# Attention opening and router order in a mixture-of-experts and attention kernel on eight cores

## The chip, the cores and the metric

The kernel runs on the eight cores of one Trainium2 chip (two dies of four), without any transfer between cores. A core has TensorE (PE), VectorE (DVE), ScalarE (ACT), GpSimd (POOL) and SyncE (SP, which only issues transfers here). The metric is device time in microseconds of the slowest core, of which less is better.

## The reference, cut to what matters

```python
x = x + 0.5 * ffn(layernorm(x))       # x: (2, 1024, 128)
x = x + attn(layernorm(x))
x = x + 0.5 * ffn(layernorm(x))       # layernorm: mean, variance + 1e-5, no weights

def ffn(x):                           # 4 experts, 2 taken per token
    logits = x @ wr + br
    gates = softmax(top_k(logits, 2))
    y = gelu(x @ w1[e] + b1[e]) @ w2[e] + b2[e]          # H = 512
    c = gelu(b1[e]) @ w2[e] + b2[e]; c_sum = sum of c over e
    return sum over taken e of gate * (y - c[e] + c_sum)

def attn(x):
    probs = softmax(x @ x.T / sqrt(128))
    vac = sum of probs below 0.01
    sparse = probs at or above 0.01, divided by (their sum + 1e-9)
    return sparse @ x + 0.01 * (vac * row sums of W)
```

## The kernel before, in words

Each core holds one batch of 1024 tokens as eight tiles of 128 (its own 256 tokens are tiles 0 and 1). It computes the first feed-forward layer for all eight tiles, since attention needs them as keys, and the attention and the second layer for its own two tiles.

Every engine runs an order written out by hand; semaphores tie them together. The first layer has 32 units (an expert, some 128-row slices of H, and 512 or 256 tokens). On TensorE `up(u)` makes x @ w1 in three fp32r products (high and low halves of x and w1), and `down(u)` makes h @ w2, three units behind (LAG = 3), in one fp32 product for units in DIRECT and for the row shares, else in three. Hidden values stand in four PSUM banks (`h_ps`). ScalarE computes the gelus, VectorE `split(u)` the low halves of h (L975), GpSimd the low halves of w1 and w2 (L796, L801). Units group into shares, one per expert and chunk. Shares 0 to 6 come out transposed (y_ps, columns are tokens), are gated by VectorE (`gate`, L989), summed in y_sum and turned back by `back` (L510); BACK_FIRST is for chunk 0, BACK_BASE for chunk 1. Shares 7 and 8 (expert 3 of chunk 1, units 28 to 31) and the four of the core's own tokens (9 to 12) come out by rows (`rows_down`, L426) and are added to X by `residual_by_rows` (L1026). The constant `y_shift = c_sum - c[e]` (made by `constant_columns` at VectorE's turn u = 10) enters a row share through TensorE: `shift_rows` (L418) starts each tile's accumulation with a transpose of y_shift's column.

A layernorm is bn_stats (L855) and bn_aggr (L860), an add of epsilon (L864) and the normalise (L870) on VectorE, with the power -0.5 on GpSimd in between (L814). In the opening, x comes in three parts (tiles 0 and 1; 2 and 3; 4 to 7), w1 of expert 0 in two halves, with b1 between them on ScalarE's queue (L726, L729). ScalarE rounds them (`w1_first_hi`, `x_hi`, both L641), VectorE makes the remainders (L885, L879). VectorE then normalises tiles 4 to 7 and computes router 0 (`router_rank`, `router_choice`), whose gates go through DRAM to be broadcast. GpSimd waits for that router before w2_lo of experts 0 and 1. The units that first use a part of x wait for it (unit 0, unit 2, unit 8).

The attention's keys come in three parts: tiles 0 to 3, tiles 4 and 5, tiles 6 and 7 (END). Each is normalised, transposed (`normed_T`, L534), copied (`aT_copy`), multiplied for both own tiles q (`scores`, L542), and goes through `exp` (L715), which also sums. `threshold`, `keep` (L1071) and `attention_sums` are VectorE's; `kept_T` (L549), `attend` (L559) TensorE's. `attend(q, 0)` waits for all six exps. Then the own tiles' norms, `x_T` (L478), and the second layer's units 32 to 39 follow; the first three are made tile by tile (`own_ups`, L406).

## Time and profile before

| | us |
|---|---|
| median of three runs | 93.92 |
| lowest and highest | 93.47, 95.16 |
| the profiled execution's own time | 93.13 |
| its span, slowest core (core 2) | 91.3 |
| spans of the eight cores | 90.3 to 91.3 |
| busy in the span: TensorE, VectorE, ScalarE, GpSimd | 85.1, 62.7, 57.3, 20.8 |

The span goes from the first to the last instruction of the slowest core; the execution's own time has 1.8 us more around it. Times in rows are microseconds from that core's start.

### The profile page before, as it was taken

How to read it: one execution, taken by the hardware profiler on the slowest of the kernel's cores; microseconds unless marked ns; L12 is line 12 of the kernel's file. 1: busy time of each engine (PE TensorE's matmuls, PEld its weight loads, DVE VectorE, ACT ScalarE, POOL GpSimd, SP SyncE). 2: the span in 40 equal slices, each digit the busy share in tenths (PEclk: the TensorE clock that was granted, in tenths of full speed). 3: DMA queues.
4: the chain of work that ended last, by engine and by line, in shares of the span. 5: the costliest groups of instructions: out<-in, count | busy, mean ns of one | idle time of the engine just before them, and what ended most of it. 6: DMA issues, size and time to landing. Idle time of an engine off the chain costs nothing.

```text
span 91.3 us, 1545 instructions; the slowest of 8 cores (90.3 to 91.3 us)
## 1 busy us (share of the span) xinstructions
PE 85.1 (93%) x497; PEld 71.3 (78%) x497; DVE 62.7 (69%) x210; ACT 57.3 (63%) x123; POOL 20.8 (23%) x33
## 2 busy tenths in 40 slices
PE   3999999979999999999999999997979989999990
PEld 3756898846868888888888999972649969999980
DVE  2185549987979997979987979879299662620141
ACT  0614998655789668687696747527765776974300
POOL 5033370560000096655050004044000220000000
PEclk9999999999999999999999999999999999999999
DMA  1989930000920003910000000000000000000001
GB/s 40 210 186 297 304 143 4 0 11 18 344 104 0 0 11 111 305 43 0 0 0 7 0 0 0 0 0 4 0 0 7 0 0 0 0 0 7 0 0 57
DMA packets 2863, 5.05 MB, mean 55 GB/s; under 512 B 680, under 2 KB 1576, under 8 KB 2600
## 3 DMA queue, kind: packets, MB, share of 16 engines
q1 hardware_dynamic: 2136, 4.56, 16.2%
q10 hardware_dynamic: 720, 0.41, 1.9%
q8 instruction: 4, 0.07, 0.3%
q14 instruction: 3, 0.02, 0.1%
HBM read 4.80 MB, written 0.16 MB: 54 GB/s over the span
## 4 chain that ended last, share of the span: by engine, by line
PE 79%; DMA 7%; DVE 6%; issue 2%; ACT 1%; ACTq 1%; DVEq 0%
PE y_ps L426 10%; PE h_ps L389 9%; PE h_ps L392 9%; PE h_ps L386 9%; DMA w_raw<-data 7%; PE y_ps L465 6%; PE y_ps L462 6%; PE y_ps L467 6%; PE y_ps L466 6%; PE h_ps L406 3%; PE y_ps L559 2%; PE prep_ps L559 2%; PE h_ps L549 2%; DVE X L1026 2%; DVE att_stats L855 1%
## 5 line engine op out<-in xcount | busy, mean ns | idle before, releaser
L975 DVE TENSOR_TENSOR h_lo<-h_ps,h_hi 128x512 fp32r<-128x512 f32 x22 | 15.1, 686 | 3.1 <-ACT h_ps L664 2.8
L660 ACT ACTIVATE h_hi<-h_ps,b_col 128x512 fp32r<-128x512 f32 x17 | 11.7, 689 | 7.3 <-PE h_ps L392 6.6
L664 ACT ACTIVATE h_full<-h_ps,b_col 128x256 f32<-128x256 f32 (+1 forms) x28 | 12.2, 496 | 5.2 <-PE h_ps L392 5.2
L386 PE MATMUL h_ps<-xT_hi,w_hi 128*128 128x512 f32 (+1 forms) x40 | 15.4, 385 | 0.0
L664 ACT ACTIVATE h_ps<-h_ps,b_col 128x512 f32<-128x512 f32 x22 | 14.4, 656 | 0.8 <-PE h_ps L392 0.8
L389 PE MATMUL h_ps<-xT_hi,w_lo 128*128 128x512 f32 (+1 forms) x40 | 14.0, 350 | 0.1
L392 PE MATMUL h_ps<-xT_lo,w_hi 128*128 128x512 f32 (+1 forms) x40 | 14.1, 352 | 0.0
L426 PE MATMUL y_ps<-w_raw,h_full 128*128 128x128 f32 x88 | 11.3, 275 | 0.0
L426 PEld LDWEIGHTS y_ps<-w_raw,h_full 128*128 128x128 f32 x88 | 10.5, 191 | 0.0
L465 PE MATMUL y_ps<-h_hi,w_lo 128*128 128x512 f32 x22 | 8.9, 407 | 0.6 <-issue 0.6
L386 PEld LDWEIGHTS h_ps<-xT_hi,w_hi 128*128 128x128 f32 x40 | 7.5, 188 | 2.1 <-issue 0.5
L389 PEld LDWEIGHTS h_ps<-xT_hi,w_lo 128*128 128x128 f32 x40 | 7.5, 188 | 1.8 <-issue 0.5
L467 PE MATMUL y_ps<-h_hi,w_hi 128*128 128x512 f32 x22 | 8.7, 394 | 0.0
L466 PE MATMUL y_ps<-h_lo,w_hi 128*128 128x512 f32 x22 | 8.7, 393 | 0.0
L392 PEld LDWEIGHTS h_ps<-xT_lo,w_hi 128*128 128x128 f32 x40 | 7.5, 188 | 1.2 <-DVE xT_lo L879 0.2
L1026 DVE SCALAR_TENSOR_TENSOR X<-y_ps,row_gates,X 128x128 f32<-128x128 f32 x11 | 3.5, 347 | 7.2 <-PE y_ps L426 7.1
L796 POOL TENSOR_TENSOR w_lo<-w_raw,w_hi 128x512 fp32r<-128x512 f32 x3 | 3.9, 1297 | 16.1 <-DVE y_sum L989 12.3
L814 POOL TENSOR_TENSOR ffn_rstd<-ffn_var_eps,neg_half 128x2 f32<-128x2 f32 (+2 forms) x5 | 3.6, 724 | 15.1 <-DVE ffn_var_eps L864 15.1
L566 PE MATMUL h_ps<-warm 128*128 128x512 f32 x13 | 5.6, 601 | 1.5 <-DVE warm L1110 1.5
L462 PE MATMUL y_ps<-h_full,w_raw 128*128 128x256 f32 (+1 forms) x20 | 6.1, 421 | 0.0
L814 POOL TENSOR_TENSOR att_rstd<-att_var_eps,neg_half 128x1 f32<-128x1 f32 (+2 forms) x4 | 3.0, 750 | 13.6 <-DVE att_var_eps L864 13.6
L801 POOL TENSOR_TENSOR w_lo<-w_raw,w_hi 128x512 fp32r<-128x512 f32 x4 | 5.1, 1295 | 3.8 <-DVE tanh_in L941 3.5
(151 smaller groups left out, 163.2 us busy)
## 6 DMA issues: line engine op xcount, KB each, us to landing
gate_all<-gate_dram SPq DMA_DIRECT2D x2, 1024.0 KB, 6.1
w_raw<-data SPq DMA_DIRECT2D x7, 256.0 KB, 7.8
X<-data SPq DMA_DIRECT2D x2, 128.0 KB, 3.5
w_raw<-data ACTq DMA_DIRECT2D x2, 128.0 KB, 5.3
X<-data SPq DMA_DIRECT2D x1, 256.0 KB, 8.6
const_in<-data ACTq DMA_DIRECT2D x1, 70.0 KB, 7.7
y<-X ACTq DMA_DIRECT2D x1, 64.0 KB, 1.6
y<-X SPq DMA_DIRECT2D x1, 64.0 KB, 1.6
```

Of the source, the lines that this page charges most:

```text
L386: mm(ps, hi, hi_x, start=True, stop=False)
L389: mm(ps, lo, hi_x, start=False, stop=False)
L392: last = mm(ps, hi, lo_x, start=False, stop=True)
L426: last = mm(rows_ps(share, t), h_full[:, u % NBUF, i * n + t * P:i * n + (t + 1) * P], w2_raw[:, k, :], start=False, stop=(k % HT == HT - ...
L462: last = mm(ps, w2_raw[:, k, :], h_full[:, b, cols], start=start, stop=stop)
L465: mm(ps, w2_lo[:, k, :], hi, start=start, stop=False)
L466: mm(ps, w2_hi[:, k, :], lo, start=False, stop=False)
L467: last = mm(ps, w2_hi[:, k, :], hi, start=False, stop=stop)
L660: nc.scalar.activation(h_hi[:, b, cols], h_ps[:, b, cols], ACT.Gelu, bias=b1_col[:, k:k + 1])
L664: last = nc.scalar.activation(full[:, b, cols], h_ps[:, b, cols], ACT.Gelu, bias=b1_col[:, k:k + 1])
L814: gp.tensor_tensor(norm.rstd[:, t], norm.var_eps[:, t], neg_half[:, t], ALU.pow).then_inc(norm.rstd_done, 1)
L975: ve.tensor_tensor(h_lo[:, b, :], h_ps[:, b, :], h_hi[:, b, :], ALU.subtract).then_inc(h_lo_done, 1)
```

## The change

- Opening: b1 and the second half of expert 0's w1 come in one load. ScalarE rounds that half ahead of x's first part, VectorE makes its remainder ahead of the first part's.
- Epsilon is no longer added by an instruction: the statistics tile gets a third group of constants (count and mean 0, sum LN_EPS * D), set once by four memsets, so that bn_aggr's variance holds it.
- Router 0 goes ahead of the norms of tiles 4 to 7 on VectorE; their transposes go behind `up(6)`; GpSimd waits for the norms.
- `shift_rows` goes. `shift_broadcast` transposes the four columns of y_shift once at u = 12, ScalarE copies them to SBUF, and VectorE adds gate * shift to X: four adds (`add_shift`) at u = 18, 19, 21, 22 for tiles 4 to 7 and eight after the own router.
- Attention: `back(BACK_BASE)` goes between the two tiles of unit 29, its residual ahead of share 7's; tiles 4 and 5 are normalised on ScalarE; scores, exps and copies are reordered; the small sums are made for each own tile by itself, the first tile's ahead of the last keep.
- Waits for h_used in `gelu` and `split` are dropped.

The diff, without renamed operands, the new tiles and semaphores, the removed body of `attention_sums`, and edits that only follow from these:

```diff
@@ -22,7 +22,7 @@
-BLOCKS = [("x0", 256), ("w1_first0", 256), ("x1", 256), ("b1", 16), ("w1_first1", 256), ("w1_1", 512), ("w2_0", 512),
+BLOCKS = [("x0", 256), ("w1_first0", 256), ("x1", 256), ("w1_first1_b1", 272), ("w1_1", 512), ("w2_0", 512),
@@ -301,11 +314,16 @@
-        SCORE_ORDER = [(0, q) for q in range(OT)] + [(c, q) for q in range(OT) for c in range(1, NPART)]
+        SCORE_ORDER = [(c, q) for c in range(NPART) for q in range(OT)]
+        EXP_ORDER = [(0, 0), (0, 1), (1, 0), (END, 0), (1, 1), (END, 1)]
...
+        def exp_count(c, q):
...
+            return EXP_ORDER.index((c, q)) + 1
@@ -403,20 +421,21 @@
-            def shift_rows(share):
...
-                _, e, _, n, _ = SHARES[share]
+            def shift_broadcast():
...
+                pe.wait_ge(c_step, 3)
+                for e in range(E):
+                    last = mm(prep_ps[:, e * P:(e + 1) * P], y_shift[:, e:e + 1].to_broadcast([P, P]), ident[:],
+                              start=True, stop=True, is_transpose=True)
+                last.then_inc(shift_ps, 1)
...
+            def rows_bank_free(share):
...
-                pe.wait_ge(c_step, 3)
-                if share == LAST_ROW_SHARE:
-                    pe.wait_ge(h_gelu, FFN1_UNITS)
-                for t in range(n // P):
-                    mm(rows_ps(share, t), y_shift[:, e:e + 1].to_broadcast([P, P]), ident[:],
-                       start=(t == 0 or share in (LAST_ROW_SHARE, LAST_SHARE)), stop=False, is_transpose=True)
@@ -576,23 +600,29 @@
             up(2)
             for u in range(END_UNITS[0]):
-                if u == 3:
-                    x_T(OWN_PART - 1)
                 if u == 1:
                     router_logits(0)
                 if u + LAG < FFN1_UNITS:
                     up(u + LAG)
+                if u == 3:
+                    x_T(OWN_PART - 1)
                 if u == 6:
                     router_logits(1)
                 if u == 9:
                     b1_shares()
+                if u == 12:
+                    shift_broadcast()
                 if u == 26:
                     back(BACK_FIRST, 0)
-                down(u)
-
-
+                if u < BACK_UNIT:
+                    down(u)
+
+            pe.wait_ge(h_gelu, BACK_UNIT + 1)
+            rows_down(BACK_UNIT, range(OT - 1))
             back(BACK_BASE, 1)
-            shift_rows(LAST_ROW_SHARE)
+            rows_down(BACK_UNIT, range(OT - 1, OT))
+
+            rows_bank_free(LAST_ROW_SHARE)
             pe.wait_ge(h_gelu, FFN1_UNITS)
             for u in END_UNITS:
                 rows_down(u, range(OT - 1))
@@ -603,9 +633,11 @@
                 scores(c, q)
             normed_T(1)
             W_row_sums()
+            for q in range(OT):
+                scores(1, q)
             normed_T(END)
-            for c, q in SCORE_ORDER[OT:]:
-                scores(c, q)
+            for q in range(OT):
+                scores(END, q)
             kept_T(0, 0)
             kept_T(0, 1)
             attend(0, 0)
@@ -652,8 +684,8 @@
-                wait(act, h_used, u - NBUF + 1)
@@ -696,15 +728,23 @@
-                copy(w1_hi[:, 0, cols], w1_raw[:, 0, cols]).then_inc(w1_hi_done, 1)
...
             def w1_split_hi(e):
...
+            def normalise_part1():
...
+                act.wait_ge(nmr_done, 1)
+                first, n = PARTS[1]
+                for t in range(first, first + n):
+                    nc.scalar.activation(aN[:, t, :], X[:, t, :], ACT.Identity, bias=neg_mean_rstd[:, t - first:t - first + 1],
+                                         scale=att_norm.rstd[:, t:t + 1]).then_inc(part1_done, 1)
@@ -722,23 +762,22 @@
             def load_w1_first(half):
-                cols = slice(half * H // 2, (half + 1) * H // 2)
-                act.dma_start(w1_raw[:, 0, cols], block_of(f"w1_first{half}")).then_inc(w1_first_in[half], 16)
+                name = ("w1_first0", "w1_first1_b1")[half]
+                cols = (slice(0, H // 2), slice(H // 2, H + K))[half]
+                act.dma_start(w1_in_sb[:, cols], block_of(name)).then_inc(w1_first_in[half], 16)
             load_w1_first(0)
-            act.dma_start(b1_col[:], block_of("b1")).then_inc(b1_in, 16)
             load_w1_first(1)
             act.dma_start(const_in[:], block_of("consts")).then_inc(consts_in, 16)
...
             w1_first_hi(0)
+            w1_first_hi(1)
             x_hi(0)
-            w1_first_hi(1)
             x_hi(1)
-            act.wait_ge(b1_in, 16)
             gelu(0)
             w1_split_hi(1)
             gelu(1)
@@ -757,18 +796,26 @@
                     w2_split_hi(2)
                 if u == 9:
                     tanh(1)
+                if u == 12:
+                    act.wait_ge(shift_ps, 1)
+                    copy(shift_all[:].rearrange("p e d -> p (e d)"), prep_ps[:]).then_inc(shift_done, 1)
             load_exp_table()
             aT_copy(0)
-            for c, q in SCORE_ORDER[:OT]:
-                exp(c, q)
+            normalise_part1()
+            exp(0, 0)
             aT_copy(1)
+            exp(0, 1)
             aT_copy(END)
-            for c, q in SCORE_ORDER[OT:]:
-                exp(c, q)
-            for q in range(OT):
-                for i in range(len(PIECES[q])):
-                    keptT_copy(q, i)
+            exp(1, 0)
+            exp(END, 0)
+            exp(1, 1)
+            keptT_copy(0, 0)
+            exp(END, 1)
+            for i in range(1, len(PIECES[0])):
+                keptT_copy(0, i)
+            for i in range(len(PIECES[1])):
+                keptT_copy(1, i)
@@ -829,7 +876,7 @@
-            pool.wait_ge(router, router_ops(1) - 1)
+            pool.wait_ge(ffn_norm.y_done, NT)
@@ -852,23 +899,26 @@
                 for t in range(first, first + n):
...
-            def norm_var(norm, part, first, n, tiles_before):
...
+            def norm_var(norm, first, n, tiles_before):
...
-                dve.wait_ge(norm.var_done, part)
-                tiles = slice(first, first + n)
-                ve.tensor_scalar(norm.var_eps[:, tiles], norm.mean_var[:, tiles, 1], LN_EPS, None,
-                                 ALU.add).then_inc(norm.eps_done, 1)
...
+            def shift_of_norm():
...
+                dve.wait_ge(att_norm.rstd_done, 2)
+                first, n = PARTS[1]
+                ve.scalar_tensor_tensor(out=neg_mean_rstd[:], in0=att_norm.mean_var[:, first:first + n, 0], scalar=-1.0,
+                                        in1=att_norm.rstd[:, first:first + n], op0=ALU.mult, op1=ALU.mult).then_inc(nmr_done, 1)
@@ -968,7 +1018,6 @@
-                wait(dve, h_used, u - NBUF + 1)
@@ -997,6 +1046,15 @@
+            def add_shift(e, tile, row, count):
...
+                if count == 1:
+                    dve.wait_ge(shift_done, 1)
+                wait(dve, shift_added, count - (OT if tile < OT else NT))
+                xt = X[:, tile, :]
+                ve.scalar_tensor_tensor(out=xt, in0=shift_all[:, e, :], scalar=row_gates[:, row, e:e + 1], in1=xt,
+                                        op0=ALU.mult, op1=ALU.add).then_inc(shift_added, 1)
@@ -1072,31 +1132,36 @@
-            def attention_sums():
...
+            def full_sum(q):
...
+                one = slice(q, q + 1)
+                ve.tensor_tensor(Z[:, one], Z_part[:, q, END:END + 1], Z_early[:, one], ALU.add).then_inc(att_small[q], 1)
+                dve.wait_ge(att_small[q], 1)
+                ve.reciprocal(inv_Z[:, one], Z[:, one]).then_inc(att_small[q], 1)
...
+            def kept_sums(q):
...
+                one = slice(q, q + 1)
+                dve.wait_ge(kept_done, piece_count(q, len(PIECES[q]) - 1))
+                ve.tensor_reduce(kept_sum[:, one], kept_part[:, q, 0:len(PIECES[q])], AX.X, ALU.add).then_inc(att_small[q], 1)
+                dve.wait_ge(att_small[q], 3)
+                ve.tensor_tensor(vac[:, one], Z[:, one], kept_sum[:, one], ALU.subtract).then_inc(att_small[q], 1)
+                ve.scalar_tensor_tensor(out=den[:, one], in0=Z[:, one], scalar=SUM_EPS, in1=kept_sum[:, one],
+                                        op0=ALU.mult, op1=ALU.add).then_inc(att_small[q], 1)
+                dve.wait_ge(att_small[q], 4)
+                ve.tensor_tensor(vac_share[:, one], vac[:, one], inv_Z[:, one], ALU.mult).then_inc(att_small[q], 1)
+                dve.wait_ge(att_small[q], 5)
+                ve.reciprocal(inv_den[:, one], den[:, one]).then_inc(att_small[q], 1)
             def attention_vacuum(q):
...
+                dve.wait_ge(att_small[q], 6)
...
             def attention_out(q):
...
+                dve.wait_ge(att_small[q], 7)
@@ -1105,24 +1170,29 @@
+            for norm in (ffn_norm, att_norm):
+                ve.memset(norm.stats[:, :, 6:8], 0.0).then_inc(eps_group, 1)
+                ve.memset(norm.stats[:, :, 8:9], LN_EPS * D).then_inc(eps_group, 1)
...
+            dve.wait_ge(eps_group, 4)
...
+            w1_first_lo(1)
...
-            w1_first_lo(1)
@@ -1130,9 +1200,9 @@
             ve.tensor_tensor(wr_parts[:, E:2 * E], wr_raw, wr_parts[:, 0:E], ALU.subtract).then_inc(wr_done, 1)
             part_stats(2)
             dve.wait_ge(before_done, E - 1)
-            normalise(ffn_norm, ffn_normed, 3, *X_PARTS[2])
             router_rank(0)
             router_choice(0)
+            normalise(ffn_norm, ffn_normed, 3, *X_PARTS[2])
             for u in range(FFN1_UNITS):
                 if u == 2:
@@ -1157,13 +1227,17 @@
                 if u == 18:
...
+                    dve.wait_ge(row_gates_done, 1)
+                if u in (18, 19, 21, 22):
+                    i = (18, 19, 21, 22).index(u)
+                    add_shift(E - 1, NT // 2 + i, i, i + 1)
...
                 if u == 28:
@@ -1176,40 +1250,43 @@
-                if u == 30:
-                    normalise(att_norm, aN, 1, *PARTS[0])
...
+            normalise(att_norm, aN, 1, *PARTS[0])
+            dve.wait_ge(shift_added, GT)
+            residual(*CHUNKS[LAST], BACK_BASE)
+            dve.wait_ge(resid_done, BACK_BASE)
...
-            residual(*CHUNKS[LAST], BACK_BASE)
-            dve.wait_ge(resid_done, BACK_BASE)
...
             for t in range(OT):
...
-            for c in range(1, len(ATT_NORMS)):
+                if t == 0:
+                    shift_of_norm()
...
+            for c in range(2, len(ATT_NORMS)):
...
-            for q in range(OT):
-                if q == 0:
-                    threshold(0)
-                for i in range(len(PIECES[q])):
-                    keep(q, i)
-                    if q == 0 and i == 0:
-                        early_sum(1)
-                    if q == 0 and i == 1:
-                        threshold(1)
-            attention_sums()
-            for q in range(OT):
-                attention_vacuum(q)
+            threshold(0)
+            keep(0, 0)
+            keep(0, 1)
+            early_sum(1)
+            keep(0, 2)
+            threshold(1)
+            full_sum(0)
+            keep(1, 0)
+            kept_sums(0)
+            attention_vacuum(0)
+            keep(1, 1)
...
+            full_sum(1)
+            kept_sums(1)
+            attention_vacuum(1)
@@ -1219,6 +1296,10 @@
+            dve.wait_ge(row_gates_done, 2)
+            for e in range(E):
+                for t in range(OT):
+                    add_shift(e, t, t, GT + OT * e + t + 1)
```

## Rows read from the trace of the kernel before

**Rows 1.** Cores: span, mean granted TensorE clock.

```profile
core 2: 91.3 us, clock 1.000
core 3: 91.0 us, clock 0.998
```

**Rows 2.** Stretches of core 2: length, busy by engine, PEclk, DMA share, GB/s.

```profile
40.00:44.00 4.00, 4.00 (x19) 3.26 (x18) 3.93 (x7) 2.98 (x6) 1.30 (x1) 1.00 0.00 0
...
48.00:52.00 4.00, 4.00 (x23) 3.39 (x22) 3.41 (x6) 2.97 (x6) 0.00 (x0) 1.00 0.02 4
```

**Rows 3.** DMA: packets, MB, share by queue, 3 to 4 us; b1's issue.

```profile
q1 hardware_dynamic: 160, 0.18, 140.1%
q10 hardware_dynamic: 165, 0.03, 18.7%
...
b_col<-data ACTq DMA_DIRECT2D x1, 8.0 KB, 3.8
```

**Rows 4.** ScalarE in order of time: core 2, then core 1.

```profile
1.19 0.46 ACTq L729 DMA_DIRECT2D b_col<-data  x1
...
7.11 0.39 ACT L641 ACTIVATE xT_hi<-prep_ps 128x256 fp32r<-128x256 f32 x1 [2.10 <-PE prep_ps L478]
8.46 0.42 ACT L641 ACTIVATE w_hi<-w_raw 128x256 fp32r<-128x256 f32 x1 [0.96 <-DMA w_raw<-data]
...
7.14 0.42 ACT L641 ACTIVATE w_hi<-w_raw 128x256 fp32r<-128x256 f32 x1 [0.15 <-DMA w_raw<-data]
```

**Rows 5.** TensorE in order of time, core 2, 0 to 24 us.

```profile
10.08 0.28 PE L386 MATMUL h_ps<-xT_hi,w_hi 128*128 128x256 f32 x1
...
19.75 0.47 PE L465 MATMUL y_ps<-h_hi,w_lo 128*128 128x512 f32 x1 [0.56 <-issue]
```

**Rows 6.** The same of core 3.

```profile
19.44 0.47 PE L465 MATMUL y_ps<-h_hi,w_lo 128*128 128x512 f32 x1 [0.31 <-issue]
```

**Rows 7.** VectorE, then GpSimd in order of time, core 2.

```profile
13.77 1.11 DVE L870 TENSOR_SCALAR ffn_normed<-X,ffn_mean_var,ffn_rstd 128x128 f32<-128x128 f32 x4 [1.20 <-POOL ffn_rstd L814]
14.80 0.17 DVE L913 TENSOR_TENSOR logits_lo<-prep_ps,const_in 128x16 f32<-128x16 f32 x1
...
17.12 2.53 POOL L801 TENSOR_TENSOR w_lo<-w_raw,w_hi 128x512 fp32r<-128x512 f32 x2 [3.46 <-DVE tanh_in L941]
```

**Rows 8.** TensorE in order of time, 75 us on.

```profile
75.48 0.38 PE L418 MATMUL y_ps<-ident,y_shift 128*128 128x128 f32 x2
75.70 1.06 PE L426 MATMUL y_ps<-w_raw,h_full 128*128 128x128 f32 x8
```

**Rows 9.** VectorE in order of time, 49 us on.

```profile
57.95 0.61 DVE L1026 SCALAR_TENSOR_TENSOR X<-y_ps,row_gates,X 128x128 f32<-128x128 f32 x2 [0.19 <-PE y_ps L426]
```

**Rows 10.** TensorE, ScalarE, VectorE in order of time, attention's opening.

```profile
60.62 1.94 PE L542 MATMUL h_ps<-aT 128*128 128x512 f32 x4
63.12 0.49 PE L534 MATMUL y_ps<-ident,aN 128*128 128x128 f32 x2 [0.56 <-DVE aN L870]
...
65.50 0.38 ACT L715 ACTIVATE expS<-y_ps 128x256 f32<-128x256 f32 x1 [0.20 <-PE y_ps L542]
...
61.64 0.35 DVE L1026 SCALAR_TENSOR_TENSOR X<-h_ps,row_gates,X 128x128 f32<-128x128 f32 x1 [0.39 <-issue]
```

**Rows 11.** DMA by queue, core 2, 62.2 to 62.9 us.

```profile
q14 instruction: 1, 0.01, 4.7%
```

**Rows 12.** TensorE, then VectorE in order of time, attention's end.

```profile
66.88 0.91 PE L549 MATMUL h_ps<-ident,kept 128*128 128x128 f32 x4 [0.55 <-DVE kept L1071]
...
73.06 0.33 PE L478 MATMUL y_ps<-ident,ffn_normed 128*128 128x128 f32 x1
...
69.36 0.15 DVE L1077 TENSOR_TENSOR Z<-Z_part,Z_early 128x2 f32<-128x2 f32 x1
...
72.66 0.34 DVE L870 TENSOR_SCALAR ffn_normed<-X,ffn_mean_var,ffn_rstd 128x128 f32<-128x128 f32 x1 [0.65 <-POOL ffn_rstd L814]
```

**Rows 13.** Groups of instructions: busy us, mean ns, idle before.

```profile
L645 ACT ACT_TABLE_LOAD x1 | 1.3, 1283 | 0.0
```

123 lines of the change are left out of this document (62 added, 61 removed).

## Prediction

> **What bounds the kernel now.** I read the cores first, then busy time by stretch, then each engine in order of time. The profiled execution took 93.13 us around a span of 91.3 us on core 2; core 3 follows at 91.0 [rows 1]. TensorE is busy 4.00 of 4 us in each of the ten stretches from 20 to 60 us (two stand in [rows 2]) and without a gap in the last stage; VectorE comes close once, 3.93 us in 40 to 44 us [rows 2]. So in most places a TensorE instruction that is added or removed moves the end by its own length, and what other engines do is free as long as it comes in time. TensorE waits in few places: in the opening for weights and split inputs, 0.56 us before unit 4's second projection [rows 5], 0.56 us between the first scores and the second normed tiles [rows 10], 0.55 us before the first kept scores [rows 12], and once at the core's own tokens. The sum goes through these, stage by stage, against the 93.13 us; the median of the runs shown is 93.92 us.
>
> **Opening.** The second half of expert 0's w1 lands late: ScalarE starts its rounding at 8.46 us after 0.96 us of waiting, and on core 1 at 7.14 us [rows 4]. Behind it TensorE starts unit 2 at 10.08 us [rows 5]. The change merges this load with b1 and so drops one load ahead of it on ScalarE's queue. In 3 to 4 us the two queues moved 160 and 165 packets but 0.18 and 0.03 MB [rows 3]: they take turns by packet, whatever its size, and b1's rows of 64 bytes took as many turns as rows of 1 KB. b1, issued at 1.19 us [rows 4], landed 3.8 us later [rows 3], at 5.0 us. The merged load takes b1's turns with 0.13 MB more, about 0.5 us at that slice's pace of 0.21 MB per us; I take 5.5 us, with bounds of 5.0 and of 8.0 us (today's, less the 0.46 us that b1's issue takes [rows 4]). The Trainium skill (DMA: Bandwidth & Descriptors, Queues, rings and completion order) says that an engine goes round the queues packet by packet; by that rule, the trace agrees, and the landing is near 5.5 us, while sharing by bytes would give 8.0 us.
>
> At 5.5 us the rounding of w1's second half, now ahead of that of x's first part, is over before the latter can start at 7.11 us [rows 4], and VectorE's remainder of it fits into VectorE's idle time before x's remainder. The dropped addition of epsilon takes 0.1 us out of the chain to the first transposes. Unit 1 then runs without its wait, and unit 2 starts at about 9.5 instead of 10.08 us on core 2. Core 3 had no such wait for w1 and gains only the 0.1 us.
>
> Next comes the wait for GpSimd's two w2 remainders, which start at 17.12 us and take 2.53 us [rows 7]; TensorE gets unit 4's projection at 19.75 us on core 2 after 0.56 us, at 19.44 us on core 3 after 0.31 us [rows 5, 6]. They now wait for the eight normed tiles. Router 0 goes ahead of the norms: now the norms start at 13.77 us after 1.20 us of idle time and the router at 14.80, 2.3 us before GpSimd [rows 7]. After the change the router starts with its logits, which I read at 13.2 us on core 3 from the order of its products; 2.2 us of router and 1.11 us of norms later, at 16.5 to 16.7 us, GpSimd starts, and it ends at 19.2 us where core 3 shows 19.35: 0.2 us earlier there. The transposes of x's second half move behind unit 6; ScalarE's copy of them, still ahead of unit 6's two gelus, then starts about 0.35 us later relative to TensorE's work, and VectorE's remainder of it comes at about 20.5 us, where unit 8's third product wants it at 20.4 us: some 0.15 us is given back. Core 2 gains 0.6 + 0.3 - 0.1 = 0.8 us, core 3 0.1 + 0.2 - 0.15, rounded down to 0.05 us since the terms overlap. The slowest is then core 3: 91.3 - (91.0 - 0.05) = **-0.35 us**, with ends of -0.8 and 0. For the median run I add -0.3: it is 0.8 us above the profiled one, and I estimate that a good third of that is weights landing late on some core, which now hurts none.
>
> **Shift rows.** Four transposes of y_shift and a copy come in at unit 12: TensorE 4 x 0.11 = **+0.44 us** (two such transposes hold TensorE 0.22 us, from 75.48 to 75.70 us [rows 8]); its wait for the constants is met, as VectorE makes them at its turn 10 and this comes at turn 12, 2.8 us of TensorE's work later. ScalarE's copy of 0.6 us lies in its idle quarter. Eight transposes leave the last stage, where TensorE never pauses after its first products: four pairs of 0.21 to 0.22 us, one of which stands in [rows 8], **-0.86 us**. Four more leave before the attention and are in its term. On VectorE four adds come in at units 18 to 22, 0.31 us each by a pair of 0.61 us [rows 9]; 1.24 us in a stretch, 40 to 52 us, whose busy time falls from 3.93 to 3.41 us of 4 [rows 2]; what the idle time doesn't take comes out of VectorE's lead over TensorE, which the four units between a product and its use of a bank give, so nothing is late. Without this cover they would cost 1.24 us. Eight adds (2.5 us) come in before the first own row share and lie in VectorE's idle time; nothing waits for the first own share's add but the last share's bank, three shares later.
>
> **Attention opening.** From unit 31's products on TensorE has the same row products and transposes but for the four of y_shift, and starts the first scores at 60.18 instead of 60.62 us [rows 10]; four pieces of 0.44 us end at 61.95 us. The tiles of part 1 are normalised on ScalarE after a factor that VectorE has ready at 60.8 us (its order laid out with today's durations: row adds of 0.31 us [rows 9] ahead, GpSimd's power for it 0.7 us), and are there by 61.4 us, so the 0.56 us before 63.12 us [rows 10] go. But TensorE works in order: transposes to 62.2 us, the copy behind the first exp to 62.7 us, two scores of 0.43 us to 63.55 us, and only then the last tiles' transposes, so that the exp that ends the first row's sum starts at 65.15 instead of 65.50 us [rows 10]. That is **-0.34 us**, of which 0.44 us are the four removed transposes; the other edits together give 0.1 us back. Ends: -0.9 us if the copies slip between, +0.2 if ScalarE is late with part 1.
>
> **Attention's end.** Now VectorE does all keeps and from 69.36 us on all small sums, some 0.1 to 0.2 us each [rows 12]. After the change the second row's threshold waits for an exp that stands behind a copy (T + 1.3 us, T being the start of the first kept transposes, 66.88 us now [rows 12]), the sums of the first row (0.9 us with its vacuum) go before the last keep, and those of the second row (1.2 us) before the first own norm. I lay this out from the same durations: TensorE ends its last attention products at T + 6.3 us against 6.2 now (73.06 us [rows 12]), but the own norm starts at T + 6.25 instead of 5.78 us (72.66 us [rows 12]), because its factor from GpSimd comes at T + 5.65 us and VectorE is in the second row's sums. The own transposes slip to T + 6.6 us: **+0.44 us**, ends 0 and +0.9.
>
> **A pause that moves.** On every core VectorE pauses 0.39 us ahead of the same row add, 61.64 us on core 2, with "issue" as its only reason [rows 10], and an instruction packet follows at 62.3 us [rows 11]. I read it as a boundary in the program, not as this add's cost. The change takes out about 19 VectorE instructions ahead of this place (22 waits and 6 epsilon adds less, some 9 more of others), so the pause falls near the second threshold and the first row's sums, where VectorE sets TensorE's pace: 0 to +0.39 us, and I take **+0.2**. Its present place costs nothing in this sum, since TensorE's order ends later there. The Trainium skill (Runtime: NRT & Kernel Launch, Instruction fetch mechanics) calls such a crossing mostly hidden; by that the term is 0 and the sum 0.2 us lower. The row does not agree at this place.
>
> **Sum.** -0.35 + 0.44 - 0.86 - 0.34 + 0.44 + 0.2 = -0.47 us: the profiled execution would come at 92.65 us. With -0.3 for late weights the median goes from 93.92 to 93.1 us, faster by 0.9%. The measurement tells about 2% (1.9 us) from no change.
>
> **Rivals.** (1) Slower: the merged load lands late. From 6.7 us on, each 0.1 us delays ScalarE's copy of x's first part, and so TensorE's first products, by as much. At 8.0 us unit 2 starts at 10.7 instead of 10.08 us, opening +0.65: the sum is +0.5, 94.4 us. Against it stand the packet counts [rows 3]; for it, landings scattered over 1.3 us [rows 4]. Chance 0.1. (2) VectorE's order costs nothing and the pause vanishes: -0.47 - 0.44 - 0.2 = -1.1, with -0.3: 92.5 us; 0.25. (3) Every part passes through, the opening at core 2's -0.8 and the attention at -0.9 too: -2.1, with -0.3: 91.5 us; 0.15. (4) The attention's new order stalls more than I see (the exp behind a copy, the first attend waiting for all six exps): +0.8, 93.9 us; 0.12. (5) The change doesn't do what it says, as by an activation table loaded twice (2 x 1.28 us [rows 13]) for the normalise on ScalarE: copies on it between exps load none; 95.7 us; 0.03. The forecast itself: 0.35.
>
> The range takes in 1 to 3 but for their tails: 91.7 to 94.3 us. Faster by over 2% (below 92.04 us) is case 3 and part of 2, 0.2; slower by over 2% is a tail of 5, 0.03.
>
> **What would show it.** Opening: w1's second rounding before 7 us, no wait before unit 1's second product. No idle time before the second normed tiles. VectorE's own norm starting over 0.4 us after its factor. Eight transposes less in the last stage. A wait of ScalarE for w1 ahead of x's first copy would make me wrong upwards; own transposes that follow the last attention product at once, downwards.

## The result, and the profile after

The changed kernel takes 94.45 us (median of six executions, 94.38 to 95.39) where the kernel before, run beside it, takes 93.69 (93.18 to 95.16). The ratio is 1.0139, with an interval of 1.0103 to 1.0175: **slower by 1.4%**, where the forecast was 0.9% faster, 93.1 us in a range of 91.7 to 94.3. The interval leaves out no change, though the difference is under 2%. (Executions in which a whole die was disturbed are left out of the ratio.)

The profiled execution took 94.38 us. Its spans by core are the first thing to read. They answer to [rows 1]:

```profile
core 2: 92.0 us, clock 0.981
core 3: 92.6 us, clock 0.980
core 4: 90.8 us, clock 1.000
core 5: 90.7 us, clock 1.000
```

Six cores are no slower than before at full clock. Two have a granted clock below 1 and are 1.3 to 1.9 us longer, and the slowest core is the kernel's time. In each of the six executions two to four cores, not the same ones, are like that: 15 of 48 core executions, with a median span of 92.6 us, against 90.7 us for the 33 others. In 57 executions of the kernel before, on four occasions, no core was (none of 456).

Where it happens shows in stretches of 2 us (columns: length, busy time of TensorE, weight loads, VectorE, ScalarE and GpSimd, PEclk, DMA share, GB/s). Core 3:

```profile
64.00:66.00 2.00, 1.43 (x7) 0.74 (x5) 0.16 (x1) 1.24 (x6) 0.00 (x0) 1.00 0.00 0
66.00:68.00 2.00, 0.84 (x4) 0.40 (x4) 1.85 (x8) 0.99 (x5) 0.00 (x0) 1.00 0.00 0
68.00:70.00 2.00, 1.74 (x9) 1.77 (x10) 1.69 (x10) 0.39 (x3) 0.00 (x0) 0.61 0.06 12
70.00:72.00 2.00, 2.00 (x12) 2.00 (x12) 1.02 (x3) 0.70 (x2) 0.00 (x0) 0.54 0.00 0
```

and core 5, which does the same work 0.4 us earlier:

```profile
66.00:68.00 2.00, 0.98 (x5) 0.57 (x6) 1.76 (x9) 1.02 (x4) 0.00 (x0) 1.00 0.00 0
68.00:70.00 2.00, 2.00 (x18) 1.96 (x19) 1.90 (x12) 0.69 (x2) 0.00 (x0) 1.00 0.06 12
```

Both cores have TensorE busy for under half of 66 to 68 us. On core 3 the clock then falls from its upper level (2.4 GHz) to its lower (1.2 GHz) just when the attention's products start, and is back at the upper one by 72 us. TensorE in order of time on core 3 (start, busy, line, operation, count, idle time before and what ended it):

```profile
66.89 0.84 PE L573 MATMUL h_ps<-ident,kept 128*128 128x128 f32 x4 [0.98 <-DVE kept L1131]
68.26 1.04 PE L583 MATMUL y_ps<-aN,keptT 128*128 128x128 f32 x4 [0.53 <-ACT expS L755]
69.09 1.06 PE L573 MATMUL h_ps<-ident,kept 128*128 128x128 f32 x4
```

The four transposes of the last row take 1.06 us. On core 5 the same four (the row at 68.39 us) take 0.60 us:

```profile
59.93 1.94 PE L566 MATMUL h_ps<-aT 128*128 128x512 f32 x4
...
62.56 1.13 PE L566 MATMUL h_ps<-aT 128*128 128x256 f32 x4 [0.25 <-ACT aT L673]
63.53 0.38 PE L556 MATMUL y_ps<-ident,aN 128*128 128x128 f32 x2
64.39 0.70 PE L566 MATMUL y_ps<-aT 128*128 128x256 f32 x2 [0.47 <-ACT aT L673]
...
66.50 0.85 PE L573 MATMUL h_ps<-ident,kept 128*128 128x128 f32 x4 [0.98 <-DVE kept L1131]
67.87 0.68 PE L583 MATMUL y_ps<-aN,keptT 128*128 128x128 f32 x4 [0.52 <-ACT expS L755]
68.39 0.60 PE L573 MATMUL h_ps<-ident,kept 128*128 128x128 f32 x4
...
73.32 0.33 PE L497 MATMUL y_ps<-ident,ffn_normed 128*128 128x128 f32 x1
```

These rows answer to [rows 10, 12]. TensorE waits four times, 2.2 us in all, between the first scores and the first attention product, where core 2 before waited twice, 1.1 us. ScalarE on the same core shows why:

```profile
60.63 0.88 ACT L746 ACTIVATE aN<-X,neg_mean_rstd,att_rstd 128x128 f32<-128x128 f32 x2 [0.79 <-DVE neg_mean_rstd L920]
61.41 0.57 ACT L755 ACTIVATE expS<-h_ps 128x512 f32<-128x512 f32 x1
...
62.13 0.39 ACT L673 ACTIVATE aT<-y_ps 128x256 f32<-128x256 f32 x1
62.41 0.59 ACT L755 ACTIVATE expS<-h_ps 128x512 f32<-128x512 f32 x1
...
63.95 0.38 ACT L673 ACTIVATE aT<-y_ps 128x256 f32<-128x256 f32 x1 [0.86 <-PE y_ps L556]
...
65.12 0.38 ACT L755 ACTIVATE expS<-y_ps 128x256 f32<-128x256 f32 x1 [0.42 <-PE y_ps L566]
...
66.97 0.38 ACT L673 ACTIVATE keptT<-h_ps 128x256 f32<-128x256 f32 x1 [1.01 <-PE h_ps L573]
67.25 0.38 ACT L755 ACTIVATE expS<-prep_ps 128x256 f32<-128x256 f32 x1
```

The last tiles' copy starts at 63.95 us. It waited 0.86 us for transposes that TensorE makes only behind the scores of part 1, and those had waited for the first copy. The last exp stands behind the copy of kept scores, and the first attention product waits for both.

In the opening the loads and waits came as the forecast laid them out. On core 3, answering to [rows 4 to 6]:

```profile
5.62 0.42 ACT L673 ACTIVATE w_hi<-w_in_sb 128x256 fp32r<-128x256 f32 x1 [1.62 <-DMA w_in_sb<-data]
6.98 0.38 ACT L673 ACTIVATE xT_hi<-prep_ps 128x256 fp32r<-128x256 f32 x1 [0.95 <-PE prep_ps L497]
...
9.39 0.31 PE L404 MATMUL h_ps<-xT_hi,w_hi 128*128 128x256 f32 x1
...
19.00 0.48 PE L484 MATMUL y_ps<-h_hi,w_lo 128*128 128x512 f32 x1 [0.20 <-issue]
```

**The table that sorts it.** Between fixed TensorE instructions the time is the same on all full-clock cores of a kernel to about 0.05 us. Medians over those cores, each a difference of two start times. "Old attention" is experiment e3: opening and shift rows changed, attention as before.

| stretch, by TensorE's order | before | after | old attention | forecast change | measured change |
|---|---|---|---|---|---|
| b1 products to first transposes back | 24.51 | 25.11 | 25.11 | +0.44 | +0.60 |
| to the first scores | 8.11 | 7.69 | 7.69 | -0.44 | -0.42 |
| to the first kept transposes (T) | 6.26 | 6.57 | 5.54 | +0.10 | +0.31 |
| to the first own transposes | 6.19 | 6.82 | 6.03 | +0.44 | +0.63 |
| to the end of the last product | 15.90 | 14.94 | 15.04 | -0.86 | -0.96 |
| sum | 60.97 | 61.13 | 59.41 | -0.32 | +0.16 |

The forecast's -0.34 for the attention's opening is the second and third line together. The forecast column leaves out the opening (-0.35, ahead of the first line), the correction for late weights (-0.3) and the pause (+0.2, which the forecast placed in the fourth line's stretch). Two things cannot be had from before and after alone. The old-attention column shows that opening and shift rows without the new attention were worth -1.56 us here, and that the new attention costs +1.72 us at full clock. The low clock comes on top, on some cores.

### The profile page after: what moved, and what is told of

It is laid out like the page before. It is cut to its first block, busy times and chain, and to the rows that moved or that the text cites. A ratio compares the mean times of both kernels' runs of the same rounds, so it can differ in the third digit from the quotient of the medians.

```text
span 92.6 us, 1487 instructions; the slowest of 8 cores (90.3 to 92.6 us)
## 1 busy us (share of the span) xinstructions
PE 85.8 (93%) x489; PEld 72.5 (78%) x489; DVE 64.7 (70%) x222; ACT 57.8 (62%) x126; POOL 20.5 (22%) x33
## 4 chain that ended last, share of the span: by engine, by line
PE 89%; DVE 4%; ACT 3%; issue 1%; DVEq 0%
PE y_ps L445 11%; PE h_ps L410 10%; PE h_ps L404 10%; PE h_ps L407 9%; PE h_ps L590 6%; PE y_ps L484 6%; PE y_ps L481 6%; PE y_ps L486 6%; PE y_ps L485 6%; PE h_ps L424 3%; PE h_ps L566 3%; PE y_ps L583 3%; PE h_ps L573 2%; PE prep_ps L510 1%; PE h_ps L445 1%
## 5 line engine op out<-in xcount | busy, mean ns | idle before, releaser
L692 ACT ACTIVATE h_hi<-h_ps,w_in_sb 128x512 fp32r<-128x512 f32 x17 | 11.7, 690 | 7.1 <-PE h_ps L410 7.0
L696 ACT ACTIVATE h_full<-h_ps,w_in_sb 128x256 f32<-128x256 f32 (+1 forms) x28 | 12.3, 496 | 4.7 <-PE h_ps L410 4.7
L696 ACT ACTIVATE h_ps<-h_ps,w_in_sb 128x512 f32<-128x512 f32 x22 | 14.5, 657 | 0.8 <-PE h_ps L410 0.8
L843 POOL TENSOR_TENSOR w_lo<-w_in_sb,w_hi 128x512 fp32r<-128x512 f32 x3 | 3.9, 1288 | 17.9 <-DVE y_sum L1038 12.6
L861 POOL TENSOR_TENSOR ffn_rstd<-ffn_mean_var,neg_half 128x2 f32<-128x2 f32 (+2 forms) x5 | 3.6, 716 | 16.5 <-DVE ffn_mean_var L907 16.5
L848 POOL TENSOR_TENSOR w_lo<-w_raw,w_hi 128x512 fp32r<-128x512 f32 x4 | 5.1, 1284 | 3.6 <-DVE ffn_normed L913 3.2
L590 PEld LDWEIGHTS h_ps<-warm 128*128 128x128 f32 x13 | 4.0, 326 | 2.3 <-DVE warm L1175 1.5
```

The lines of the kernel that those rows point to most:

```text
L590: mm(h_ps[:, NBUF - 1, :], warm[:, 0:P], warm[:], start=True, stop=True)
L692: nc.scalar.activation(h_hi[:, b, cols], h_ps[:, b, cols], ACT.Gelu, bias=b1_col[:, k:k + 1])
L696: last = nc.scalar.activation(full[:, b, cols], h_ps[:, b, cols], ACT.Gelu, bias=b1_col[:, k:k + 1])
```

## Experiments

Each kernel was run beside the kernel before on the same chip. The groups stood on three chips: e1 to e4 on one, e5 to e8 and e12 to e14 on another, e9 to e11 on a third. There the kernel before took 93.27, 93.00 and 92.95 us, so times of different groups compare to about 0.3 us only; stretches of TensorE's order do not have this spread. "Waiting" is TensorE's idle time between the first scores and the first attention product, median of the profiled full-clock cores; "sc-T" and "T-own" are the third and fourth stretch of the table; "low" counts core executions with a mean granted clock under 0.99.

| kernel | us | ratio to before (95%) | full-clock span, median | waiting | sc-T | T-own | low |
|---|---|---|---|---|---|---|---|
| before | 93.0 to 93.7 | 1 | 90.7 | 1.16 | 6.26 | 6.19 | 0 of 456 |
| after | 94.45 | 1.014 (1.010 to 1.018) | 90.7 | 2.23 | 6.57 | 6.82 | 15 of 48 |
| e1 after, TensorE filled | 92.88 | 0.997 (0.994 to 1.001) | 90.85 | 1.07 | 6.57 | 6.82 | 0 of 80 |
| e2 after, last exp first | 93.29 | 1.002 (0.998 to 1.006) | 90.5 | 1.77 | 6.57 | 6.40 | 10 of 80 |
| e3 old attention | 91.18 | 0.982 (0.979 to 0.985) | 89.1 | 0.78 | 5.54 | 6.03 | 0 of 32 |
| e4 attention alone | 95.13 | 1.020 (medians, no interval) | 91.7 | 2.23 | 6.57 | 7.03 | 12 of 32 |
| e5 e3 + end order | 91.80 | 0.986 (0.980 to 0.992) | 89.4 | 0.81 | 5.54 | 6.40 | 0 of 32 |
| e6 e3 + opening order | 93.06 | 0.999 (0.996 to 1.003) | 90.15 | 1.74 | 6.57 | 6.03 | 12 of 80 |
| e7 e3 + back in two | 91.21 | 0.981 (0.975 to 0.988) | 89.2 | 0.78 | 5.54 | 6.03 | 0 of 32 |
| e8 e3 + gap | 93.84 | 1.008 (1.005 to 1.011) | 89.8 | 1.86 | 6.62 | 6.03 | 30 of 80 |
| e9 e3 + part 1 on ScalarE | 91.61 | 0.983 (0.975 to 0.992) | 89.15 | 0.82 | 5.60 | 6.03 | 0 of 32 |
| e10 opening alone | 91.95 | 0.989 (0.982 to 0.995) | 89.7 | 0.83 | 5.54 | 6.03 | 0 of 32 |
| e11 e8, gap filled | 92.32 | 0.993 (0.990 to 0.996) | 90.2 | 1.16 | 6.62 | 6.03 | 0 of 80 |
| e12 after, order mended | 92.00 | 0.987 (0.981 to 0.993) | 89.8 | 1.28 | 6.03 | 6.40 | 0 of 32 |
| e13 e6, TensorE's order old | 91.97 | 0.984 (0.976 to 0.992) | 89.25 | 1.15 | 5.68 | 6.03 | 0 of 32 |
| e14 e9, copy between exps | 91.22 | 0.978 (0.972 to 0.984) | 89.05 | 0.81 | 5.60 | 6.03 | 0 of 32 |

### Is it the clock? e1, e8 and e11

**e1** adds idle matmuls to the changed kernel.

```
+            fill(1, prep_ps[:])                 # fill: matmuls on zeros
             for q in range(OT):
                 scores(END, q)
+            fill(3, y_ps[:, 1, :])
             kept_T(0, 0)
             kept_T(0, 1)
+            fill(1, y_ps[:, 1, :])
```

> The changed kernel with five idle matmuls of TensorE added in the attention's opening (on zeros, into banks that nothing reads): one ahead of the scores of the last two tiles, three ahead of the first kept transposes, one behind the second ones. Nothing is taken away. Theory 1 (the loss is the granted clock, which falls on some cores behind a stretch in which TensorE waits more than before): clock 1.0 on all eight cores in every execution, spans 90.2 to 91.2 us on all cores, 92.6 to 93.3 us for the kernel, 1.0 to 1.8 us under the changed kernel's 94.4. Theory 2 (the new order of VectorE and ScalarE in the attention costs its time itself): as the changed kernel or 0.1 us above it, 94.4 to 94.6, since all its waits stay. Theory 3 (the opening or the shift's new adds cost it): the same, 94.4 to 94.6. Theory 4 (the low clock has nothing to do with the kernel and strikes cores at random): one to three cores in each execution stay at 0.98, 94.4.

Measured: 92.88 us with all 80 core executions at full clock. Five instructions more make it 1.6 us faster, and every stretch of the table stays the same to 0.01 us. Core 3 of it in the stretches that were sparse:

```profile
64.00:66.00 2.00, 1.76 (x10) 1.27 (x9) 0.16 (x1) 0.85 (x5) 0.00 (x0) 1.00 0.00 0
66.00:68.00 2.00, 1.71 (x9) 0.98 (x8) 1.24 (x7) 0.85 (x5) 0.00 (x0) 1.00 0.00 0
68.00:70.00 2.00, 1.71 (x13) 1.43 (x14) 1.73 (x8) 1.02 (x4) 0.00 (x0) 1.00 0.05 12
```

Theory 1 holds; 2 and 3 are wrong about the step from 92.9 to 94.4 us, and so is 4. But e1 is not shown to be faster than before (0.997, with 1 inside the interval), though the opening and the shift rows should have made it so: something else is lost as well, at full clock.

**e8** makes the gap without any of the new attention: two unused additions on VectorE in the kernel e3.

```
                 if q == 0:
                     threshold(0)
+                    for i in range(2):
+                        ve.tensor_tensor(y_gated[:, i, :], y_sum[:, 0, :], y_sum[:, 1, :], ALU.add)
```

> The old-attention kernel (e3_old_attention) with two additions of 512 elements a row on VectorE (about 0.6 us each, results unused) between the first threshold and the first keep, so that TensorE waits about 1.2 us longer ahead of the first kept transposes and nothing else changes. Clock theory: TensorE's waiting between first scores and first attention product goes from about 1.0 to 2.2 us, as in the changed kernel, and about a third of the cores fall behind it to a clock near 0.98: cores at full clock 90.3 us, those others 91.9 to 92.2, the kernel 93.9 to 94.3 us. Rival (only length counts, the low clock comes from something else in the changed attention, such as ScalarE's work or the order of products): all cores at 1.0 and 92.4 us.

**e11** is e8 with `fill(3, y_ps[:, 1, :])` ahead of the first kept transposes.

> e8_gap (two unused additions on VectorE ahead of the first keep, 93.84 us, 30 of 80 core executions at a clock near 0.98) with three idle matmuls of TensorE put into the wait that the gap makes, between the last scores and the first kept transposes. Clock theory: all cores at 1.0 although nothing comes earlier, spans 89.6 to 90.4 us, 92.2 to 92.4 us, so 1.5 us faster with three instructions more. Rival (the fall comes from VectorE's or ScalarE's side or from the length of the attention): cores at the lower clock as in e8_gap, 93.8 us.

Measured: e8 93.84, e11 92.32 us. The gap came out at 1.08 us (6.62 against 5.54) and cost 2.66 us in e8; filled, it cost 1.14 us. In e8 every one of ten executions had low cores, in e11 none. Core 5 of e8 and core 5 of e11:

```profile
64.00:66.00 2.00, 1.31 (x7) 0.81 (x5) 1.09 (x4) 1.77 (x8) 0.00 (x0) 1.00 0.00 0
66.00:68.00 2.00, 1.02 (x5) 0.55 (x6) 2.00 (x8) 0.49 (x2) 0.00 (x0) 1.00 0.01 4
68.00:70.00 2.00, 2.00 (x13) 2.00 (x14) 1.97 (x12) 0.87 (x2) 0.00 (x0) 0.68 0.03 8
70.00:72.00 2.00, 2.00 (x12) 2.00 (x11) 0.94 (x6) 0.60 (x1) 0.00 (x0) 0.50 0.00 0
```

```profile
64.00:66.00 2.00, 2.00 (x10) 1.75 (x11) 0.59 (x3) 1.49 (x8) 0.00 (x0) 1.00 0.00 0
66.00:68.00 2.00, 1.03 (x6) 0.36 (x5) 2.00 (x9) 0.41 (x3) 0.00 (x0) 1.00 0.02 4
68.00:70.00 2.00, 2.00 (x16) 1.76 (x17) 2.00 (x7) 1.15 (x3) 0.00 (x0) 1.00 0.03 8
```

The idle matmuls of e11 lie in 64 to 66 us (busy 2.00 for 1.31); 66 to 68 us is as sparse in both. So the fall follows from TensorE's waiting and from nothing that only the new attention has. One thing weakens this pair: e8 and e11 ran on different chips, and no kernel with a fall was run on e11's. e1 has no such flaw, as cores of e2 and e4 fell on its chip. The full-clock cores of e8 were at 89.8 us, not the 90.3 expected; e3's 89.1 and the gap of 1.08 make 90.2, which is what e11 shows on all its cores. From the b1 products to the last product both take 60.50 us on every full-clock core of the profiled executions, so the difference lies ahead of those products (they start at 26.96 us in e8 and 27.31 us in e11, by the median). Why the cores of e8 that kept their clock are the ones that started early was not settled.

### Which part costs at full clock? e3, e4, e10

**e3** is the changed kernel with the attention's part taken back (orders of scores, exps, copies and sums, part 1's normalise, the last transposes back in one piece).

> The changed kernel with the attention as it was before (orders of scores, exponentials, copies and VectorE's sums, the second part's normalise on VectorE, the last transposes back in one piece); the new opening, the epsilon inside the variance and the shift's adds on VectorE stay. Theories 1 and 2 (the attention's part carries the loss): clock 1.0 on all cores and 92.3 to 93.2 us; by the sum on record the opening (-0.35), the correction for the median run and the shift's transposes (+0.44 -0.86) are left, -0.8 us against before. Theory 3 (opening or shift carries it): 94 or more, as the changed kernel. Theory 4 (clock at random): cores at 0.98 in most executions here as well.

**e4** is the reverse, the kernel before with the attention's part alone.

> The kernel before with the attention's part of the change alone: the opening, the two-step epsilon and the shift's transposes on TensorE stay as before. Theory 1: some cores of each execution fall to a granted clock near 0.98 behind the attention's opening and are about 1.5 to 2 us longer than the others; the others stand within 0.3 us of before; 94.5 to 95.5 us against before's 93.7. Theory 2: all cores 0.7 to 1 us longer at clock 1.0. Theory 3: no slower than before, 93.3 to 93.9, at clock 1.0.

**e10** is the kernel before with the opening's part alone.

> The kernel before with the opening's part of the change alone: the merged load, w1's second half rounded ahead of x's first, the router ahead of the norms, the transposes behind unit 6's products, epsilon in the statistics, and the dropped waits; shift rows and attention as before. By the sum on record: the typical core 0.1 us and the slowest core 0.35 to 0.65 us faster than before. If the pause of VectorE of 0.39 us ahead of the attention is a place in the instruction stream, it moves here too, by the six additions of epsilon and the dropped waits, and the stretch from first scores to first kept transposes falls from 6.26 us to about 5.6 us, another 0.6 us: spans 89.9 us typical, 90.2 us slowest, 92.1 us. If the pause belongs to the row add, it stays and only the two additions of epsilon (0.3 us) go from that stretch: 92.5 us. All cores at clock 1.0.

Measured: e3 91.18, e4 95.13, e10 91.95 us. e3 beat every number that I had for it, by 1.1 us. e4 confirms theories 1 and 2 together: 12 low cores of 32 at 93.3 us, and the others 1.0 us above before. Theory 1 had put those at most 0.3 us above it. e10 says where e3's surprise came from: sc-T falls from 6.26 to 5.54 us by the opening's edits alone. VectorE on core 5 of before, and then of e10, at the row add of [rows 10]:

```profile
60.18 0.18 DVE L860 BATCH_NORM_AGGREGATE att_mean_var<-att_stats 128x2 f32<-128x6 f32 x1
60.40 0.15 DVE L864 TENSOR_SCALAR att_var_eps<-att_mean_var 128x1 f32<-128x1 f32 x1
60.95 0.35 DVE L1026 SCALAR_TENSOR_TENSOR X<-h_ps,row_gates,X 128x128 f32<-128x128 f32 x1 [0.40 <-issue]
```

```profile
59.36 0.20 DVE L865 BATCH_NORM_AGGREGATE att_mean_var<-att_stats 128x2 f32<-128x9 f32 x1
59.62 0.35 DVE L1026 SCALAR_TENSOR_TENSOR X<-h_ps,row_gates,X 128x128 f32<-128x128 f32 x1
```

From the statistics to the row add it was 0.77 us and is 0.26 us. The addition of epsilon and the pause are both gone. The addition does not bring the pause with it: on the same core of before, the row add ahead of this one starts 0.11 us after its addition of epsilon. The packet of [rows 11], at 61 to 62 us on core 5 before, comes between 66 and 68 us in e10 and between 68 and 70 us after the change, and no pause with reason "issue" is left on VectorE in either. In e4 it is still there, on core 5 at the same add:

```profile
61.17 0.35 DVE L1065 SCALAR_TENSOR_TENSOR X<-h_ps,row_gates,X 128x128 f32<-128x128 f32 x1 [0.39 <-issue]
```

By the count of records in the traces, waits that stand as instructions of their own included, 187 of VectorE's instructions lie ahead of this add in before and 187 in e4, but 164 in e10 and 167 after the change (the forecast had about 19 less). That fits a place in the instruction stream, as the forecast had it; no run moves the place alone, and where it went no pause shows. VectorE's chain set the 0.56 us that TensorE waited behind the first scores [rows 10]. Taking pause and epsilon out of that chain together was worth 0.72 us with the old attention; their shares were not measured apart.

e3 against e10 leaves the shift rows: +0.59 at unit 12, -0.44 ahead of the scores, -0.22 and -0.69 in the last stage, -0.76 us. By median span it is 0.6 us (89.7 to 89.1).

### Which edit of the attention? e2, e5, e6, e7

```
e2 (on after)            e5 (on e3)                 e7 (on e3)
+exp(END, 1)             +keep(0, 2)                +rows_down(BACK_UNIT, range(OT - 1))
 keptT_copy(0, 0)        +threshold(1)               back(BACK_BASE, 1)
-exp(END, 1)             +full_sum(0) ... as after  +rows_down(BACK_UNIT, range(OT - 1, OT))
```

e6 (on e3) has `normalise_part1()` on ScalarE and the new order of scores, copies and exps, without the copy ahead of the last exp.

> The changed kernel with the last exponential of ScalarE (the last two tiles' scores against the second query tile) ahead of the copy of the first kept transposes, so that the first attention product no longer waits for a copy and then an exponential: TensorE's wait of 0.53 us at 68.3 us goes, or moves to the copy. Theory 1 (granted clock): TensorE's idle time before the first attention products stays near 2.2 us because the copy now comes 0.4 us later, so cores at a lower clock remain, 94.2 to 94.6. Theory 2 (this order costs its own time): 0.2 to 0.4 us faster, 94.0 to 94.2, on every core alike.

> The changed kernel with the old attention (e3_old_attention, 91.18 us, spans 88.6 to 89.3 us), and of the attention's part only VectorE's new order at its end put back: the second row's threshold behind the first row's last keep, and the sums of each row by themselves, those of the second ahead of the first own norm. ScalarE's order stays the old one. Theory A (the end's order costs by its own waits): in the changed kernel 6.82 us lie between the first kept transposes and the last own transposes but one, in e2_exp_first 6.40, in the old attention 6.03; so this one should show 6.3 to 6.4 us there, spans of 89.4 us and 91.5 us in all, at clock 1.0. Theory B (the end's loss is all from the copy ahead of the exponential): 6.03 to 6.1 us there, 91.2 us.

> The old-attention kernel (e3_old_attention) with only the attention's opening put back: the second part normalised on ScalarE, and the new orders of scores, copies and exponentials; the copies of kept scores all behind the exponentials, VectorE's end order old. From the first scores to the first kept transposes the changed kernel takes 6.57 us, e3_old_attention 5.54. Theory A (this order costs it: the copy of the last tiles stands behind two exponentials and the two normalises of 0.4 us each): 6.5 us in this stretch, spans of 90.1 us at full clock. TensorE then waits about 1.9 us between first scores and first attention product instead of 1.0, so by the clock theory one core in eight or so falls to a clock near 0.98 and is 1.5 us longer: 92.2 us where none does, 93.0 to 93.5 where one does. Theory B (the loss in the opening comes from the transposes back in two pieces and the residual ahead of the row adds): no more than 5.7 us in the stretch, 91.3 us.

> The old-attention kernel (e3_old_attention) with only the last transposes back put between the row products of their unit, and VectorE's residual ahead of the row adds, as in the changed kernel. Theory A (this edit is harmless or helps a little, VectorE gets part 1's statistics up to 0.3 us earlier relative to TensorE's last row products): 91.0 to 91.3 us. Theory B (this edit is what delays VectorE ahead of the scores): 91.5 to 92.2 us, with TensorE waiting before the second normed tiles.

Measured: e2 93.29, e5 91.80, e6 93.06, e7 91.21 us. e7 is nothing, as theory A had it. e5 costs 0.37 us in T-own (6.03 to 6.40), theory A. e2 takes off 0.42 us (6.82 to 6.40): that is the copy ahead of the last exp. Its low cores fell to 10 of 80, which I had not expected, and the kernel gained 1.2 us, not at most 0.4. e6 costs 1.03 us (5.54 to 6.57), theory A, and brings low cores: 12 of 80. The three terms are 1.03 + 0.42 + 0.37 = 1.82; 0.10 comes back behind them (15.04 to 14.94), and the rest, 1.72, is the whole difference of after and e3 in the first table.

### Which edit of the opening's order? e9, e12, e13, e14

e9 is e3 with only `normalise_part1()` on ScalarE. The others:

```
e13 (on e6), and e12 (on after) as well     e12, besides                   e14 (on e9)
+normed_T(END)                              -aT_copy(1)                    exp(0, 0)
 scores(1, q) for both q                     exp(0, 1)                    +aT_copy(1)
-normed_T(END)                              +aT_copy(1)                    exp(0, 1)
 scores(END, q) for both q                   aT_copy(END)                 -aT_copy(1)
                                            and exp(END, 1) as in e2       aT_copy(END)
```

> The old-attention kernel (e3_old_attention, 91.18 us) with only the second part's normalise moved to ScalarE; scores, copies and exponentials in the old order, both copies together behind the first two exponentials. Theory A (in the changed kernel the loss in the attention's opening is the order, the copy of the last tiles behind a second exponential and TensorE's transposes of them behind two scores): the two normalises of 0.4 us delay the first two exponentials by about 0.2 us and the copies with them, so 5.7 to 5.8 us from first scores to first kept transposes where the old attention has 5.54 and the changed kernel 6.57; 91.4 us. Theory B (the loss is ScalarE's two normalises themselves): 6.2 us or more there, 92.0 to 93 us with a core at the lower clock in some executions.

> e6_opening_order (93.06 us, 6.57 us from first scores to first kept transposes) with one change: TensorE transposes the last tiles ahead of the scores of part 1, not behind them. If TensorE's order carries the loss, as these transposes then wait only for VectorE's normalise at 62.5 us and ScalarE's copy of them follows its second exponential at once: 5.6 to 5.8 us in the stretch, TensorE's waiting near 1.0 us, no core at the lower clock, 91.4 to 91.6 us. If the order of the scores or of ScalarE carries it: 6.3 us or more, and 92.5 to 93 us with some cores at the lower clock.

> The changed kernel with three places of order undone and all else kept: TensorE's transposes of the last tiles ahead of the scores of part 1, both copies of the transposed tiles behind the first two exponentials, and the last exponential ahead of the first kept copy. Theory (order carries the direct loss, idle time of TensorE the clock's): from first scores to first kept transposes 6.0 us (6.57 in the changed kernel; 5.60 with part 1 on ScalarE and scores row by row, plus one score of 0.43 us), from there to the last own transposes but one 6.40 (6.82), TensorE's waiting up to the first attention product 1.2 to 1.3 us instead of 2.2 and so no core at the lower clock; spans 90.0 us, 92.0 us in all against the changed kernel's 94.4. Rival (the normalise on ScalarE and VectorE's end order carry most of it): 93 us or more.

> e9_part1_scalar with ScalarE's copy of part 1 between the first two exponentials, scores row by row and TensorE's transposes of the last tiles ahead of them. Where the new order's useful half is kept and the other left out, the scores of part 1 start at 62.65 instead of 62.93 us and the last tiles' copy ends at 63.2: 5.3 to 5.5 us from first scores to first kept transposes (5.60 in e9, 5.54 with the old attention), spans 89.0 us, 91.0 us in all, no core at the lower clock; that would be the fastest of all kernels by 0.1 to 0.2 us. Rival (the last tiles' copy, now behind the second exponential alone, comes later than before): 5.6 to 5.8 us and 91.3 to 91.5 us.

Measured: e9 91.61, e13 91.97, e12 92.00, e14 91.22 us. The normalise on ScalarE costs 0.06 us (5.60, where 5.7 to 5.8 was expected), so it is the order. e13 brings 6.57 down to 5.68 us with one move, the last tiles' transposes ahead of the scores of part 1. ScalarE in e13, core 0, beside the rows of after above:

```profile
60.77 0.88 ACT L742 ACTIVATE aN<-X,neg_mean_rstd,att_rstd 128x128 f32<-128x128 f32 x2 [0.80 <-DVE neg_mean_rstd L913]
...
63.12 0.39 ACT L669 ACTIVATE aT<-y_ps 128x256 f32<-128x256 f32 x1
```

The last tiles' copy starts 2.35 us behind the normalises, with no wait, where it started 3.32 us behind them. e13's 91.97 us is above the 91.4 to 91.6 expected, though its stretch is as expected: one core started late in the profiled execution (90.3 us against 89.0 to 89.4), and with four executions the interval is 0.976 to 0.992. e12 hit all its numbers. e14 gained nothing over e9 in the stretch, so its rival was right about the stretch (the time, 91.22 us, is just under the rival's 91.3): the scores started sooner, the last tiles' copy did not end sooner.

e3, e7 and e14, at 91.2 us, beat both kernels; e12, with every part of the change kept and three places of order mended, does too.

## Why the prediction was wrong

**The step that failed: the granted clock.** No term and no rival priced TensorE's waits by anything but their length. The forecast itself put more idle time into the attention's opening and its end (the second score pair late, the first attend behind a copy) and never asked what the clock does there. Before, the same stretch had its 0.56 and 0.55 us of waiting [rows 10, 12] at clock 1.00, and nothing in that trace shows a fall in it; the warm-up products at the kernel's start were the only sign that there is such a state. It costs 1.6 us by e1 (94.45 to 92.88), and 1.5 us by e8 against e11. The result is 1.35 us above the forecast of 93.1 us, so this alone takes it out of the range.

**Attention opening, -0.34: missed.** Measured -0.11 (-0.42 + 0.31). The four removed transposes were right to 0.02 us. The rest was forecast at +0.10 and came to +0.31. From the start of the first scores (60.18 us in the forecast, 59.93 on core 5) the forecast put the last tiles' transposes at 3.37 us and the exp that ends the first row's sum at 4.97 us; they start at 3.60 and 5.19 us. About half of the slip is ahead of part 1's scores (2.63 for 2.52 us), half is those two scores themselves, which hold TensorE 0.97 us (62.56 to 63.53) and not 0.86. The transposes of the last tiles come, as I wrote, "only then", and the copy of them waited 0.86 us for them. I saw the cause and priced it 0.2 us short. And I counted from before alone. The gain available there was 0.72 us, and this order gave it away: e3.

**Attention's end, +0.44: mis-sized.** Measured +0.63: 0.42 for the exp behind a copy, which I named in rival 4 and in my layout priced only through the second threshold, and 0.37 for VectorE's sums, less 0.16 that the dropped epsilon gives back (6.19 to 6.03 in e10). The threshold at T + 1.3 us was right (67.83 against 66.50 us). Rival 4's mechanism is what happened at full clock; its 0.8 us compares with 0.42 + 1.03. Rival 1 has a time of 94.4 us, next to the measured 94.45, and that is chance: its late load did not come. The range ended at 94.3 us, below this rival's own time.

**The pause, +0.2: wrong in sign.** The runs fit a pause that moves with the instruction stream, but at its new place none shows (0), and its old place was not free. So the 0.63 us measured behind T agrees with the forecast's 0.44 + 0.2 by chance. "Its present place costs nothing, since TensorE's order ends later there" holds for the new order alone. The Trainium skill (Runtime: NRT & Kernel Launch, Instruction fetch mechanics) calls such a crossing mostly hidden; where the instruction packet comes after the change the trace agrees (no "issue" row), at the old place it does not (0.40 us).

**Shift rows: right in kind, low by 0.16 us in the first part.** +0.60 for +0.44, and -0.96 for -0.86. Of the 0.60 us the transposes and the products next to them account for 0.47 us. The other 0.14 us comes in evenly behind them: twelve 512-column products take 2.80 us where they took 2.77. e3 shows it too and e10 does not, so it goes with the shift edit; why was not settled. The adds on VectorE delay no stretch of the table.

**Opening: right in its steps, its size not shown.** The load landed at 5.6 us, forecast 5.5; units 2 and 4 start at 9.39 and 19.00 us on core 3, with 0.20 us of the wait for GpSimd left. Over eight profiled cores the slowest b1 products start at 27.52 us where they did at 28.00. That is -0.48 for -0.35, but from one execution each, and others scatter more: 27.49 us in e4, which has the old opening, and 28.15, 28.74 and 28.39 us in e1, e9 and e13, which have the new one. Late loads still hurt there. On core 5 of e13 VectorE waits 1.95 us for the second part of x, ahead of the first tiles' normalise, and TensorE then 1.09 us for those tiles. On core 4 of e9 TensorE waits 0.98 us for w2. So the correction of -0.3, made because late weights "now hurt none", is not borne out in full: over all executions without a low core the slowest core is 0.35 us above the execution's median core with the new opening and 0.55 us before (medians of 57 executions each). What remains of a kernel's gain over before when the stretches of the table are taken off is -0.15 us on average over e1, e3, e5, e7 and e9 to e14 (from -0.55 to +0.39), where the forecast had -0.35 and -0.3.

Without the fall of the clock the time would have been inside the range, but not faster by 0.9%: e1, which has every term of the change, takes 92.88 us and is at 0.997 (0.994 to 1.001) of before. And that rests on errors that cancel: the attention and the first shift term cost more than forecast, the pause and the last stage less.

## What to carry to other kernels

Price a wait of the matrix engine twice: by its length, and by what the granted clock may do behind it. Look for the stretch where busy time is already lowest, and treat every edit that adds idle time there as a risk of over a microsecond on some cores, which on eight cores is a risk in nearly every execution; read spans and clock by core before anything else. When two queues hand work to and fro, an operation that prepares the next round goes ahead of the one that finishes this one: here one move of two transposes was worth 0.9 us and the low clock. And test a change of several parts by leaving one out: a part that is worth 1.6 us can stand beside one that takes it back.

## What the runs showed of the chip

The fall comes after several short waits, none longer than 1.0 us in after (2.2 us in all) and one of 1.63 us in e8. It is no function of their sum alone: e6, e2 and e8 are close in it (1.74, 1.77 and 1.86 us) and differ by three times in their counts (12, 10 and 30 of 80), and e8, with the most, has its added wait in one piece. Of two cores with the same instructions one keeps its clock and the other doesn't (cores 5 and 3 above). The Trainium skill (TensorE: Matmul & The Clock Gate, Part 1) says that the monitor's timing runs free of the kernel's start; that some cores fall and others don't (15 of 48 after the change) agrees with it.

Once low, the clock doesn't come back with the work at once: core 3 is busy for 2.00 of 2 us at 0.54. Each group of four transposes then takes 1.06 instead of 0.60 us, and from the first attention product to the end of the last it is 6.48 and 6.83 us on cores 2 and 3, against 5.33 on the others.

ScalarE's normalise of a 128x128 tile with scale and bias by row starts every 0.40 us (two in 0.88 us), VectorE's every 0.26 to 0.28 us (four in 1.11 us, [rows 7]).

What stays open: why e8 drops more cores than e2 or e6 at nearly the same sum of waits; why the products behind the four transposes of y_shift each start a little later than before; and what the pause of VectorE alone costs.
